# Head attention: Z between subtraction and scores, the product with v during the maximum, the inverse in the product's bank, projections in halves

### Which function is being tuned?

```python
def _L0_attn_ref(x, Wq, bq, Wk, bk, Wv, bv, Wo, bo):   # x: (16, 512, 256), 16 heads of 16
    q = (x @ Wq.T + bq).reshape(B, S, H, D)
    k = (x @ Wk.T + bk).reshape(B, S, H, D)
    v = (x @ Wv.T + bv).reshape(B, S, H, D)
    scores = jnp.einsum('bqnd,bknd->bnqk', q, k) / jnp.sqrt(jnp.float32(D))
    attn = jax.nn.softmax(scores, axis=1)              # over the heads
    out = jnp.einsum('bnqk,bknd->bnqd', attn, v)
    out = out.transpose(0, 2, 1, 3).reshape(B, S, E)
    return out @ Wo.T + bo
...
    x = _layernorm(x + _L0_attn_ref(x, ...), axis=-1)
    x = _layernorm(x + _L0_ffn_ref(x, ...), axis=-1)   # two layers of local attention and a gated MLP
    return x
```

### What was edited?

In block u TensorE now subtracts the maximum, sums Z of block u-2, computes the four banks of scores of block u+1 without a pause for the product, and only then the product of block u-3. VectorE works on Z of block u-3 instead of u-2. The inverse ZI moves from the bank of Y and Z to the bank of O; the sum of Z waits for the inverse before it. VectorE scales 11 heads instead of 12 and GpSimd 5. The residual sum moves between the inverse and its copy. The projections of q and k are put one half (one k step) in a block, blocks 1 to 10, and those of v in blocks 12, 13, 14 and 14; the packs go at blocks 7 and 12 instead of 9 and 11. The bias of the output comes as three bf16 terms in one matmul. x is loaded once for the transposes, into one tile, and again in rows for the residual.

```diff
@@
-    T_AT, QK_AT, V_AT, V_OUT_AT = 5, (6, 7, 8, 9), (10, 12, 13, 14), (13, 15)
+    T_AT, V_AT, V_OUT_AT = 0, (12, 13, 14, 14), (14, 15)
+    QK_AT = ((1, 2), (4, 5), (6, 8), (9, 10))
+    READY_AT = tuple(at[1] for at in QK_AT)
     PARTS = 3
-    DVE_HEADS = 12
-    X_AT = 4
-    PACK_AT = (9, 11)
-    LAST_LAG = 7
+    DVE_HEADS = 11
+    PACK_AT = (READY_AT[1] + 2, READY_AT[3] + 2)
+    LAST_LAG = 9
...
     S = bank("S", (P, HEADS, P))
-    O = bank("O", (P, CT, P))
+    O = bank("O", (P, CT + 1, P))
+    ZI = O[:, CT]
     YZ = bank("YZ", (P, 2, CH))
     Y = YZ[:, 0]
     Z = YZ[:, 1, :P]
-    ZI = YZ[:, 1, P:]
...
@@ GpSimd
-                nn, back, uu = lagged(n, u, 2, UNITS)
+                nn, back, uu = lagged(n, u, 3, UNITS)
                 if exists(nn):
                     normalise(nn, uu)
...
@@ VectorE, after the maximum of block u
-                nn, back, uu = lagged(n, u, 2, UNITS)
+                nn, back, uu = lagged(n, u, 3, UNITS)
+                nr, _, ur = lagged(n, u, 5, UNITS)
+                residual_now = ur % TILES == TILES - 1 and exists(nr)
                 if exists(nn):
                     U = UNITS * nn + uu
                     dve.wait_ge(s_z, U + 1)
...
+                    need(dve, s_av, U)
+                    no, _, uo = lagged(n, u, 4, UNITS)
+                    if uo % TILES == TILES - 1 and exists(no):
+
+                        dve.wait_ge(s_oT, TILES * no + uo // TILES + 1)
                     nc.vector.reciprocal(ZI, Z).then_inc(s_zr, 1)
+                if residual_now:
+                    qt = ur // TILES
+                    dve.wait_ge(s_Y, TILES * nr + qt + 1)
+                    dve.wait_ge(s_xr[qt % 2], 16 * (2 * nr + qt // 2 + 1))
+                    need(dve, s_n, TILES * nr + qt - 1)
+                    nc.vector.tensor_tensor(resid[qt % 2][:], Y, x_res[qt % 2][:], ALU.add).then_inc(s_r, 1)
...
@@ TensorE
-            nc.tensor.matmul(Y, ones_row[0:1, :], bo_row[0:1, :], start=True, stop=False, skip_group_check=True)
+            nc.tensor.matmul(Y, ones_b[:], bo_rows[:], start=True, stop=False, skip_group_check=True)
...
         def sum_z(nn, uu):
 
             U = UNITS * nn + uu
+            need(pe, s_zr, U)
             pe.wait_ge(s_zt, 2 * U + 2)
...
                 if exists(n):
                     less_max(UNITS * n + u, u)
-                nv, back, uv = lagged(n, u, 3, UNITS)
-                pv = par if not back else 1 - par
+                nn, _, uu = lagged(n, u, 2, UNITS)
+                if exists(nn):
+                    nr, _, ur = lagged(n, u, 5, UNITS)
+                    if ur % TILES == TILES - 1 and exists(nr):
+                        pe.wait_ge(s_r, TILES * nr + ur // TILES + 1)
+                    sum_z(nn, uu)
                 for b in range(4):
                     if exists(n) and u < UNITS - 1:
                         scores_bank(n, par, r, u + 1, b)
-                    elif exists(n) and exists(n + 1):
+                    elif ahead:
                         scores_bank(n + 1, 1 - par, r + par, 0, b)
-                    if exists(nv):
-                        times_v(nv, uv, pv, b)
...
-                nn, _, uu = lagged(n, u, 1, UNITS)
+                nn, back, uu = lagged(n, u, 3, UNITS)
                 if exists(nn):
-                    sum_z(nn, uu)
+                    for part in range(4):
+                        times_v(nn, uu, par if not back else 1 - par, part)
```

More of the change, by code:

```diff
@@ L40, in exists, with less_at_of @@
     return not isinstance(n, int) or 0 <= n < SEQS
-def less_at_of(qk_at, u):
-    return [(i, 1) for i in range(4) if u == qk_at[i] + 2] + [(i, 0) for i in range(4) if u == qk_at[i] + 1]
+def less_at_of(ready_at, u):
+    return [(i, 1) for i in range(4) if u == ready_at[i] + 2] + [(i, 0) for i in range(4) if u == ready_at[i] + 1]
 def head_attention(nc, ctx, x_in, w, x_out, consts, W0=None, raw=None):
@@ L71, in head_attention @@
     bv_rows, bo_row = sb("bv", [P, CH]), sb("bo", [1, CH])
-    x_tok = [sb(f"x{i}", [P, TILES, CH]) for i in range(2)]
+    bo_terms, bo_rest, bo_rows = sb("bo_t", [1, 3, CH], BF16), sb("bo_r", [1, 2, CH]), sb("bo_b", [3, CH], BF16)
+    ones_b = sb("ones_b", [3, P], BF16)
+    x_tok = sb("x", [P, TILES, CH])
+    x_res = [sb(f"xr{i}", [P, CH]) for i in range(2)]
     xT = sb("xT", [P, CT, SEQ])
@@ L97, in head_attention @@
     s_w0 = sem("next_weights_loaded")
-    s_x = [sem(f"x_loaded{i}") for i in range(2)]
+    s_x = sem("x_loaded")
+    s_xr = [sem(f"x_rows_loaded{i}") for i in range(2)]
+    s_bo = sem("bias_terms")
+    s_bor = sem("bias_rows")
     s_pz = sem("vpad_zeroed")
@@ L158, in parts_at @@
     def parts_at(u):
-        first = [(i, part) for i in range(4) if u == QK_AT[i] + 1 for part in range(2)]
-        last = [(i, 2) for i in range(4) if u == QK_AT[i] + 2]
+        first = [(i, part) for i in range(4) if u == READY_AT[i] + 1 for part in range(2)]
+        last = [(i, 2) for i in range(4) if u == READY_AT[i] + 2]
         return first[:1] + last + first[1:]
@@ L169, in head_attention @@
     ORDER = part_count_order()
-    LESS = [(i, part) for u in range(UNITS) for i, part in less_at_of(QK_AT, u)]
+    LESS = [(i, part) for u in range(UNITS) for i, part in less_at_of(READY_AT, u)]
     def units_of(n):
@@ L176, in _, with load_x, load_rows @@
     def _(sp):
-        def load_x(n, par):
-            sp.dma_start(x_tok[par][:], x_in[bass.ts(n, 1), :, :].rearrange("a (t p) c -> p (a t) c", p=P)
-                         ).then_inc(s_x[par], 16)
+        def load_x(n):
+            sp.dma_start(x_tok[:], x_in[bass.ts(n, 1), :, :].rearrange("a (t p) c -> p (a t) c", p=P)
+                         ).then_inc(s_x, 16)
+        def load_rows(n, qt):
+            need(sp, s_r, TILES * n + qt - 1)
+            sp.dma_start(x_res[qt % 2][:], x_in[bass.ts(n, 1), qt * P:(qt + 1) * P, :].rearrange("a p c -> p (a c)")
+                         ).then_inc(s_xr[qt % 2], 16)
         def pack(n, par, which):
@@ L195, in _ @@
         sp.dma_start(bo_row[:], w["bo"].unsqueeze(0)).then_inc(s_w, 16)
-        load_x(0, 0)
+        load_x(0)
+        sp.wait_ge(s_bo, 5)
+        for t in range(3):
+            sp.dma_start(bo_rows[t:t + 1], bo_terms[0:1, t]).then_inc(s_bor, 16)
         if W0 is not None:
@@ L204, in one @@
             for u in units_of(n):
-                if u == X_AT and exists(n) and exists(n + 1):
-                    need(sp, s_r, TILES * n)
-                    load_x(n + 1, 1 - par)
+                if u == 0 and exists(n) and exists(n + 1):
+                    sp.wait_ge(s_pt, 8 * n + CT)
+                    load_x(n + 1)
+                nn, back, uu = lagged(n, u, 3, UNITS)
+                if uu % TILES == TILES - 1 and exists(nn):
+                    load_rows(nn, uu // TILES)
                 if u in PACK_AT and exists(n) and exists(n + 1):
                     pack(n + 1, 1 - par, PACK_AT.index(u))
-                nn, back, uu = lagged(n, u, 7, UNITS)
+                nn, back, uu = lagged(n, u, 9, UNITS)
                 if uu % TILES == TILES - 1 and exists(nn):
@@ L245, in rstd_of @@
             nc.gpsimd.tensor_tensor(rstd[qt % 2][:], vareps[qt % 2][:], half[:, 0:1], ALU.pow).then_inc(s_rs, 1)
+        nc.gpsimd.memset(ones_b[:], 1.0).then_inc(s_pz, 1)
         for i in range(2):
@@ L256, in one @@
                     sum_heads(n, u)
-                nn, back, uu = lagged(n, u, 6, UNITS)
+                nn, back, uu = lagged(n, u, 7, UNITS)
                 if uu % TILES == TILES - 1 and exists(nn):
@@ L300, in one @@
                         nc.scalar.activation(probs[u % NE][:, hs], S[:, hs], ACT.Exp, scale=HDIM ** -0.5).then_inc(s_exp, 1)
+                parts_now = parts_at(u) if exists(n) and exists(n + 1) else []
+                if exists(n) and exists(n + 1) and u == T_AT + 1:
+                    evacuate_xT(n + 1)
+                for i, part in parts_now[:-1]:
+                    part_of_qk(n + 1, i, part)
                 nn, back, uu = lagged(n, u, 3, UNITS)
@@ L305, in one @@
                     need(act, s_Y, TILES * nn + qt - 1)
[L306 to L312, removed]
+                    nc.scalar.activation(oT[qt % 2][:], O[:, 0:CT], ACT.Copy).then_inc(s_oT, 1)
+                for i, part in parts_now[-1:]:
+                    part_of_qk(n + 1, i, part)
+                nn, back, uu = lagged(n, u, 9, UNITS)
                 if uu % TILES == TILES - 1 and exists(nn):
@@ L332, in _ @@
         dve.wait_ge(s_w, 16 * 8)
-        dve.wait_ge(s_pz, 2)
+        rest = [bo_row[0:1], bo_rest[0:1, 0], bo_rest[0:1, 1]]
+        for t in range(3):
+            if t:
+                dve.wait_ge(s_bo, 2 * t - 1)
+                nc.vector.tensor_tensor(rest[t], rest[t - 1], bo_terms[0:1, t - 1], ALU.subtract).then_inc(s_bo, 1)
+                dve.wait_ge(s_bo, 2 * t)
+            nc.vector.tensor_copy(bo_terms[0:1, t], rest[t]).then_inc(s_bo, 1)
+        dve.wait_ge(s_pz, 3)
         evacuate_v(0, 0, 0)
```

(62 more changed lines are left out.)

### What did one profiled run look like?

How to read it: one execution, slowest core, us unless ns; L and a number is a source line. 1 busy time by engine, 2 the same in 40 slices (tenths; PEclk the granted TensorE clock), 3 DMA queues, 4 the chain that set the end, 5 groups by cost and what they waited for, 6 DMA issues and landing times.

```text
span 4839.1 us, 98965 instructions
## 1 busy us (share of the span) xinstructions
PE 4498.9 (93%) x36992; PEld 3533.5 (73%) x36992; DVE 3325.2 (69%) x5999; ACT 2595.3 (54%) x5984; POOL 2307.6 (48%) x1654
## 2 busy tenths in 40 slices
PE   5999999999999986999999999999999999999998
PEld 3555555555555555888888888888888888888887
DVE  3787878888887884666666666666666666666665
ACT  2443443444444434666666666666666666666664
POOL 3777777777777772333333333333333333333332
PEclk8999999999999997999999999999999999999999
DMA  4344433333344401000000000000000000000000
GB/s 77 45 55 56 58 47 45 46 49 46 45 53 54 58 12 55 11 19 13 19 16 13 19 16 13 20 15 24 17 23 20 19 25 20 19 21 22 21 19 25
DMA packets 128895, 151.35 MB, mean 31 GB/s; under 512 B 16959, under 2 KB 94614, under 8 KB 128406
## 3 DMA queue, kind: packets, MB, share of 16 engines
q1 hardware_dynamic: 128406, 144.63, 17.2%
HBM read 43.93 MB, written 25.17 MB: 14 GB/s over the span
## 4 chain that ended last, share of the span: by engine, by line
PE 38%; issue 9%; DVE 8%; ACT 3%; POOL 3%; SPq 0%; DMA 0%; DVEq 0%; POOLq 0%; ACTq 0%
PE b_X L1326 8%; PE b_M L1371 7%; PE b_F L1397 6%; PE b_M L1449 4%; PE b_F L1476 3%; PE b_S L1351 3%; PE b_S L1360 2%; ACT b_p L1085 2%; PE b_S L1342 2%; PE b_M L1440 1%; DVE b_hn L1184 1%; POOL b_rn L917 1%; PE b_X L1308 1%; DVE b_ss L1111 1%; DVE b_mx L1132 1%
## 5 line engine op out<-in xcount | busy, mean ns | idle before, releaser
L300 ACT ACTIVATE a_p<-a_S 128x512 f32<-128x512 f32 x1024 | 528.8, 603 | 858.3 <-PE a_S L467 858.3
L343 DVE TENSOR_REDUCE a_nm<-a_S 128x128 fp32r<-128x2048 f32 x256 | 585.9, 2289 | 295.1 <-PE a_S L457 295.1
L230 POOL TENSOR_TENSOR a_z<-a_p 128x1024 f32<-128x1024 f32 x256 | 602.4, 2353 | 192.9 <-ACT a_p L300 191.0
L1085 ACT ACTIVATE b_p<-b_S,b_nb,b_rn 128x256 f32<-128x256 f32 (+1 forms) x1024 | 536.7, 534 | 222.7 <-DVE b_nb L1135 221.9
L1326 PE MATMUL b_X<-b_wqkv,b_hT 128*128 128x512 f32 x2304 | 651.4, 418 | 1.3 <-DVE b_hT L1159 1.3
L1397 PE MATMUL b_F<-b_hnT,b_w 128*114 128x256 f32 (+1 forms) x4608 | 628.7, 285 | 10.6 <-issue 10.6
L1397 PEld LDWEIGHTS b_F<-b_hnT,b_w 128*114 128x114 f32 (+1 forms) x4608 | 572.4, 177 | 25.2 <-issue 11.9
L910 POOL TENSOR_TENSOR b_t<-b_t 128x512 f32<-128x512 f32 x128 | 165.4, 1292 | 830.7 <-DVE b_t L1109 830.7
L1326 PEld LDWEIGHTS b_X<-b_wqkv,b_hT 128*128 128x128 f32 x2304 | 419.1, 191 | 85.1 <-DVE b_hT L1159 1.7
L1144 DVE TENSOR_SCALAR b_a<-b_F,w_b 114x256 f32<-114x256 f32 (+1 forms) x384 | 184.0, 479 | 431.6 <-ACT b_g L1006 431.6
L238 POOL TENSOR_TENSOR a_p<-a_p,a_zi 128x512 f32<-128x512 f32 x256 | 328.7, 1284 | 307.3 <-DVE a_zi L356 307.3
(11 more groups left out here) (137 smaller groups left out, 8598.4 us busy)
## 6 DMA issues: line engine op xcount, KB each, us to landing
a_q<-a_parts SPq DMA_DIRECT2D x128, 256.0 KB, 10.1
a_k<-a_parts SPq DMA_DIRECT2D x128, 256.0 KB, 15.6
a_x<-in_x SPq DMA_DIRECT2D x16, 512.0 KB, 3.8
x_after_heads<-a_n SPq DMA_DIRECT2D x64, 128.0 KB, 1.7
b_x<-x_after_heads SPq DMA_DIRECT2D x16, 512.0 KB, 4.0
x_after_layer<-b_xo SPq DMA_DIRECT2D x32, 256.0 KB, 2.2
b_x<-x_after_layer SPq DMA_DIRECT2D x16, 512.0 KB, 3.9
b_x<-x_after_heads SPq DMA_DIRECT2D x32, 256.0 KB, 2.9
```

The source lines that it names most:

```text
L230: nc.gpsimd.tensor_tensor(z8[:], e[:, 0:8], e[:, 8:16], ALU.add).then_inc(s_zt, 1)
L300: nc.scalar.activation(probs[u % NE][:, hs], S[:, hs], ACT.Exp, scale=HDIM ** -0.5).then_inc(s_exp, 1)
L343: nc.vector.tensor_reduce(out=negmax[u % 2][:], in_=S[:].rearrange("p h q -> p q h"), axis=AX.X, op=ALU.max, negate=True).then_inc(s_nm, 1)
L1085: last = nc.scalar.activation(probs[hf][:, i, keys(w_)], SB[:, i, keys(w_)], ACT.Exp, bias=nb[hf][:, i:i + 1], scale=rn[w_ % 2][:, h:h + 1 ...
```

### How fast was the old version?

| | before |
|---|---|
| median of the runs | 4840.17 us |
| the profiled execution's own time | 4840.9 us |
| its span | 4839.1 us |
| PE, DVE, ACT, POOL busy | 93%, 69%, 54%, 48% |
| L484, product with v, PE, whole stage | 440.6 us for 256 blocks, 1.72 us each |
| L467, subtraction of the maximum, PE | 336.2 us for 256 blocks |
| L457, scores, PE | 412.6 us for 256 blocks |
| L497, sum Z, PE, from 600 to 1500 us | 150.7 us for 131 blocks |
| L416, one f32 matmul of a q or k projection, two instructions | about 0.9 us in the timeline near 900 us |
| DMA share from 900 to 936 us, the q and k packs of one sequence | 0.92 to 1.11 |

### What happened to the run time?

Run time went down by 2.6%.

The kernel after takes 4711.7 us (median of 4 runs, 4709.03 to 4718.85) against 4842.54 us before (4 runs): a ratio of 0.9737, 95% interval 0.9721 to 0.9752, 131 us less. The profiled execution spans 4712.5 us.

What follows compares the result with a forecast made beforehand. The prediction took a closed chain through TensorE, ScalarE and VectorE to set each head-attention block. Its terms: 4840 - 180 (shorter blocks) + 45 (k pack wait) + 5 (start and end) = 4710 us, range 4640 to 4785.

Steps and rivals of the forecast that it cites:

- The closed chain: Head attention: subtraction, exponential, scores, maximum, next subtraction, paced by the product between score banks; bare chain 6.2 to 5.6 us.
- The work must fit under the maximum: Head attention: Z under the exponential; TensorE's 2.4 us under the maximum holds product 1.4 and half a projection 0.9.
- The sum: Head attention's 256 blocks: 6.1 us a block, 0.7 less than before, 180 us saved.
- What is given back: Seam between sequences: k pack gets about 20 us, needs 18 or more; 3 us in each of 15 more, 45 us.
- the two value projections of block 14: Block 14 of a sequence: two value projections were said not to fit beside the product under the maximum.
- start and end: Start and end of the kernel: claimed to cost 5 us.
- The way to slower: Head attention: inverse sharing the product's bank, Z waiting, over 7 us a block, about 4900 us; slower overall 0.04.

### Why was the prediction right?

The time, 4710 us predicted and 4711.7 measured, and the three large terms hold; two smaller steps missed.

- **The closed chain.** The prediction said that a block is set by subtraction, exponential, scores and maximum, that the product with v between the banks of scores paces them, and that the maximum would follow the subtraction by 3.3 us instead of 3.86, a bare chain of 5.6 us instead of 6.2. Measured: 3.19 us and 5.53 us instead of 6.12. With the product alone moved behind the scores in the kernel before, a block without extra work took the same 5.53 us. That is the main cause of the shorter chain; it came with Z still where it was.
- **The work must fit under the maximum.** The prediction put Z under the exponential and the product with half a projection under the maximum, and counted that they fit. With the product alone moved the kernel took 4811.35 us beside 4835.17, only 24 us less, since blocks with projections stayed TensorE-bound (29.75 us for blocks 7 to 10 against 29.48). With everything but Z's move it took 4787.01 us, with everything 4711.7: Z in the shadow of the exponential is worth 75 us. The measured gain is thus the two together, a chain of 5.53 us and TensorE's work arranged to fit it: 9 of 16 blocks run at 5.53 to 5.54 us, and the four blocks that held the q and k projections fell from 29.48 to 22.64 us, 6.8 of the 11.6 us that a sequence gains outside the seam between two sequences. With both halves of a projection in one block it took 4736.05 us, so the halving is worth 24 us.
- **Not shown alone.** The rest of the change was not run by itself: the four projections no longer in four blocks in a row, the 11 heads instead of 12 on VectorE, the residual sum between the inverse and its copy, and the bias of the output in bf16. The bias rows, once in four blocks, went from 0.63 us up to the next matmul to 0.21, over 64 outputs 27 us at most (an estimate). The blocks with the residual took 7.2 and 7.5 us with the product alone moved and 6.1 and 6.2 in the kernel after, so some of the gain is theirs.
- **The sum.** The prediction took 0.7 us a block over 256 blocks, 180 us: 0.6 from the chain in every block, and so 0.1 from projections and outputs. It was a mean with two faults in it that nearly cancel. Blocks 1 to 14 take 5.76 us (80.68 / 14), 0.83 less than before: 0.59 from the chain, but in 14 blocks instead of 16, and 3.4 us a sequence from the blocks with extra work, twice what 0.1 a block gives. Outside the seams the stage gained 185 us. The seams gave back 47 us and start, end and layers 11 us, so the gain in the profiles is 127 us (4839.1 to 4712.5). That the forecast came within 2 us of the median is partly luck: a gain too small by 5 us met costs too small by 8 us, and the medians differ by 4 us more than the profiled executions.
- **What is given back.** Predicted: about 20 us from the k pack's start to its use, 18 or more needed, 3 us a sequence, 45 us. Measured: the transfer takes 19.8 us, TensorE's waits for it from 100 us on grew from 20.8 to 72.2 us (51.4 us, 3.4 a sequence), and the two blocks of the seam grew by 3.1 us a sequence, 47 us in all. With the pack one block earlier the kernel took 4630.19 us: the cost of the wait is the 4.7 us themselves and more, as TensorE returned from it at a granted clock of 0.52, near the lower of its two levels (1.2 GHz), with scores of 1.89 us instead of 1.12. The Trainium skill warns of this on its page "TensorE: Matmul & The Clock Gate", section "Loop structure matters more than you think": a long wait for DMA between matmuls lets the array's clock fall. This trace agrees.
- **Missed: the two value projections of block 14.** They were said not to fit under the maximum. The product was estimated at 1.4 us and takes 1.0, and VectorE's copy of v holds the maximum back, so that the product starts 0.6 us before it (957.67 and 958.29): the next subtraction follows the end of the maximum by 0.06 us (960.63 and 960.57). The term that was mis-sized is the product. But the fit is partly luck: by the copy the maximum starts 5.95 us after the one before, not 5.53, and without these 0.4 us the projections would have ended about 0.5 us behind it (an estimate from these rows).
- **Missed: start and end, 5 us.** The first maximum comes 0.5 us later and the way from the last one to the layers is 0.5 us longer. But the layers, whose code is unchanged, took 3006.6 us from their first matmul to the end instead of 2996.1. Of these 10 us, 9.1 stand in one wait of TensorE that no engine releases (15.5 us instead of 6.4 us). It belongs to neither Z's place nor the halves nor the pack: the three variants of the kernel after have it too (15.3 to 17.1 us, layers of 3008.6 to 3012.3 us), and the kernel before with only the product moved does not (6.3 us, 2993.4 us). Why is open.
- **The way to slower** was that the inverse in the product's bank, with Z waiting for it, closes a chain of over 7 us a block. It did not: the inverse starts as the maximum ends (907.32 and 912.86 in the trace, 5.54 us apart), and Z's sum follows the subtraction at once. Only in blocks with the residual does Z's sum wait for the residual sum behind the inverse, 13.8 us in 31 waits from 600 to 1500 us: blocks 4, 8 and 12 take 6.05 to 6.22 us.

The product put back between the banks in the kernel after was not run: there it would need factors that VectorE makes in the same block.

### What carries over to other kernels?

In a closed chain through several engines, look at what stands between two instructions that wait for each other, bank by bank: independent work put there to fill the gaps also paces them. Put in each gap only what is shorter than the gap (Z under the exponential, product and half a projection under the maximum), and count what the longest gap must hold. When a pipeline gets faster, transfers counted in blocks get less time; a deadline kept in microseconds was worth 81.5 us here, well over half of the gain itself.

### What did the runs show of the hardware?

- A copy from SBUF to SBUF of 2 MB in eight transfers of 256 KB took 19.8 us, 106 GB/s, with the DMA share near 1.1 and 120 and 121 GB/s in two windows of 4 us, other transfers included. Each of the eight writes into only 16 of the 128 partitions. The Trainium skill, "DMA: Bandwidth & Descriptors", section "Where 436 GB/s comes from", gives 435 GB/s for the 16 ports of SBUF together as the bound of transfers within SBUF; the measured rate is about a quarter of that. No run here writes into more partitions, so these traces do not show whether that is why.
- In the kernel after, 4.69 us of idle TensorE, to 967.43, came with a granted clock of 0.52 and 0.63 in the windows 965 to 969 and 969 to 973 us. With the pack earlier, waits of 1.87 and 2.26 us with 0.96 us of matmuls between them were followed by a clock of 0.50 for 6 us and a sum of Z of 1.91 us instead of 1.08.
- 32 matmuls of the product take 1.0 us on their own from start to next start; between the banks of scores each quarter took about 0.35 us, 1.4 us together.
- The unchanged second stage ran 10 to 16 us longer behind the changed first one in four kernels, mostly in waits with no visible releaser.
- With the k pack a block earlier, the first block of a sequence took 9.8 to 10.4 us where the program's loop begins a new pass and 5.8 to 6.2 us elsewhere.
